# An attention stage on one Trainium2 core: the maxima's small transfers move from SyncE's queue to ScalarE's, and SyncE's order of transfers is rewritten

## The chip, the core and the metric

The kernel runs on one core of a Trainium2 chip. The metric is the device time of one launch in microseconds (us), the median over runs. The core has TensorE (PE), VectorE (DVE), ScalarE (ACT), GpSimd (POOL), SyncE (SP), which here issues every transfer, and 16 DMA engines that all transfers share.

## What is computed

Eight samples of 1024 tokens with 256 channels go through a modulated layer norm and causal attention with 16 heads, and then through a two-layer network with local attention. The reference's core, cut:

```python
h = _layernorm(x) * (1 + ca) + sa
x = x + ga * attention(h, Wq, bq, Wk, bk, Wv, bv, Wp, bp)      # 16 heads of 16 channels, causal softmax
h = _layernorm(x) * (1 + cb) + sb
x = x + gb * two_layers(h, ...)                                # local attention and a gated MLP, twice
```

## The kernel before

Four stages run one after the other: the modulation rows, the attention stage (`attention_stage`, which ends near 1495 us of the span) and twice `layer_stage`. The change touches the attention stage alone.

**Loops.** The attention stage works on one sample after another (`turns` = 8). PE, ACT and DVE each run the same `program`: a "lead" (preparation of sample 0 and its group 0), a "body" in a hardware loop for i = 0 to 6, and a "closing". The 16 heads form four groups of four. A body runs groups 1, 2 and 3 of sample i and then group 0 of sample i + 1. Each group has 12 steps, n = 0 to 11. I write (g, n) for step n of group g.

**A step.** PE fills three PSUM slots (`ring`) in rotation. In each step come scores of head pair 0, a "first pass" unit, the product with V of the step before (`meet_values`), scores of pair 1 and another first-pass unit. A first pass computes raw scores only to find each row's maximum: DVE reduces them (`reduce_unit`, L1050). ACT takes the exponential of the scores (`exponentials`, L728). PE can't fill a slot again before ACT or DVE has read it. So the fill three places behind a score waits for that score's exponential.

**The maxima.** First passes run four steps ahead of their group. When a group's units are done, DVE joins the maxima (L1060), PE transposes them at step 8, ACT writes the rounded part into `m_part` (`maxima_high`, step 8, L742), DVE the remainder (`maxima_low`, step 9, L1065, which signals `max_taken`). Four transfers of 8 KB then carry `m_part` into two extra rows of `q_st` (`pass_maxima`, L530 to L536), and PE waits for them (`max_loaded`) ahead of step 0 of the next group. There are 32 such passes, 128 transfers, all on SP's queue.

**The next sample.** PE, ACT and DVE prepare sample i + 1 inside body i. At (1, 0) PE transposes `xl`, at (1, 1) to (1, 8) it computes two halves each of four matrices of q and k. ACT writes each half's rounded part to `qk_p` (`qk_high`, L717), DVE the remainder (`qk_low`), then SP stores two buffers of `qk_p` in turn to DRAM (`store_parts(j)`, L510) and reads them back in another layout (`load_stacks(g)`, 12 transfers, L523). Matrix j uses buffer j % 2, so ACT's `qk_high` for matrix 2, first due at (1, 5), waits until the store of matrix 0 has landed (`parts_stored`).

**The end of a sample.** At (0, 3) to (0, 7) the attention output is projected and gated. POOL adds it to `x1` (L665), DVE takes the statistics (`x1_statistics`), ACT and DVE form the inverse root, POOL writes `f_t` (L634 to L641) and signals `f_done`. SP stores `x1` (L547) and `f_t` (L573), and once `f_t` has landed it loads the next sample's modulation rows and `x1` (`load_rows`, L540 and L543).

**SP's order.** SP is one queue: what it waits for holds up all that stands behind it. Its order before is written out by hand in `later_groups(a)`: stacks, parts and maxima in the order in which they come due, then `store_x1(a)`, `begin_next(a + 1)` (load of `x` for a + 3, parts 0 and 1 and stacks of group 0 for a + 2), `pass_maxima(2, a + 1)`, and only then the wait for `f_done` with the store of `f_t` and `load_rows(a + 1)`.

Of the kernel before, what the change touches and what calls it, by code (L numbers as in the profile page):

```python
# [17 lines left out]
F32 = mybir.dt.float32  # L18
# [7 lines left out]
P = 128  # L26
B, T, C = 8, 1024, 256
TB = T // P
CK = C // P
NMOD = 6  # L30
# [4 lines left out]
G1 = H1 // 4  # L35
# [224 lines left out]
LAST = G1 - 1  # L260
# [89 lines left out]
def attention_stage(nc, sems, x_in, w_in, b_in, mod_dram, x1_dram, f_dram, parts_unused, max_unused, turns):  # L350

    with ExitStack() as ctx:
# [127 lines left out]
        def has_maxima(mode, g):  # L480
            return mode != "closing" or g < LAST
# [5 lines left out]
        def _(sp):  # L487
# [37 lines left out]
            def scores_are_met(g, i):  # L525
                sp.wait_ge(values_met.sem, values_met.at(i, g * NSTEP))
                sp.sem_inc(stacks_free.sem, 1)

            def pass_maxima(g, a):
                sp.wait_ge(max_taken.sem, max_taken.at(a, g + 1))  # L530
                for r in range(2):
                    for j in range(2):
                        sp.dma_start(q_st[64 * r + KROWS + j:64 * r + KROWS + j + 1, 2 * g:2 * g + 2, :]
                                     .rearrange("j p (b t) -> j (p b) t", t=P).bitcast(F32),
                                     m_part[2 * TB * r:2 * TB * (r + 1), j, :].bitcast(F32))\
                          .then_inc(max_loaded[g].sem, 16)  # L536

            def load_rows(a):
                sp.wait_ge(f_stored.sem, f_stored.at(a, 0))
                sp.dma_start(modb[:, :, :].rearrange("p r c -> p (r c)"), mod_rows(a, 2, NMOD - 1))\  # L540
                  .then_inc(mod_loaded.sem, 16)
                sp.wait_ge(x1_stored.sem, x1_stored.at(a, 0))
                sp.dma_start(x1[:, :, :], rows_of(x_in, a)).then_inc(xr_loaded.sem, 16)  # L543

            def store_x1(a):
                sp.wait_ge(x1_done.sem, x1_done.at(a, 2))
                sp.dma_start(rows_of(x1_dram, a), x1[:, :, :]).then_inc(x1_stored.sem, 16)  # L547

            def begin_next(a):
                load_x(a + 2, (a + 2) % turns)  # L550
                store_parts(0, a + 1)
                store_parts(1, a + 1)
                load_stacks(0, a + 1)

            def later_groups(a, last=False):

                scores_are_met(2, a)
                load_stacks(1, a + 1)
                store_parts(2, a + 1)
                store_parts(3, a + 1)  # L560
                pass_maxima(3, a)
                scores_are_met(3, a)
                load_stacks(2, a + 1)
                pass_maxima(0, a + 1)
                scores_are_met(4, a)
                load_stacks(3, a + 1)
                pass_maxima(1, a + 1)
                store_x1(a)
                if not last:
                    begin_next(a + 1)  # L570
                pass_maxima(2, a + 1)
                sp.wait_ge(f_done.sem, f_done.at(a, 1))
                sp.dma_start(rows_of(f_dram, a), f_t[:, :, :]).then_inc(f_stored.sem, 16)  # L573
                load_rows(a + 1)

            store_parts(0, 0)
            store_parts(1, 0)
            load_stacks(0, 0)
            load_x(1, 1)
            store_parts(2, 0)  # L580
            store_parts(3, 0)
            for g in range(1, G1):
                load_stacks(g, 0)
            pass_maxima(0, 0)
            load_rows(0)
            pass_maxima(1, 0)
            begin_next(0)
            pass_maxima(2, 0)
            with sp.Fori(0, turns - 2) as i:
                later_groups(i)  # L590
            later_groups(turns - 2, last=True)
            pass_maxima(3, turns - 1)
            store_x1(turns - 1)
            sp.wait_ge(end_done, 2)
            sp.dma_start(rows_of(f_dram, turns - 1), f_t[:, :, :]).then_inc(f_stored.sem, 16)
            sp.wait_ge(f_stored.sem, f_stored.at(turns, 0))
            sp.wait_ge(x1_stored.sem, x1_stored.at(turns, 0))
            sp.wait_ge(x_loaded.sem, x_loaded.at(turns, 1))
# [91 lines left out]
        def _(act):  # L690
# [7 lines left out]
            def program(mode, i):  # L698
# [38 lines left out]
                def maxima_high(g, a):  # L737
# [3 lines left out]
                        act.wait_ge(loaded.sem, loaded.at(a, NMAX if other < g else 0))  # L741
                    act.activation(m_part[:, 0, :], misc[0:4 * TB, 0:P], ACT.Copy).then_inc(max_hi.sem, 1)  # L742

                if mode == "lead":
                    inverse_root(act, chain, "x", 0)
                    for c in range(CK):
                        high(("xT", c), xT_hi, 0)
                    for m in MATRICES:
                        for half in range(2):
                            qk_high(("qk", m, half), 0)  # L750
                    inverse_root(act, chain, "x", 1)
                    maxima_high(0, 0)
                    act.wait_ge(lo_split, 1)
                for g, a in groups(mode, i):
                    nxt, nxt_a = (g + 1) % G1, a + (g + 1) // G1
                    for n in range(NSTEP):
                        for pair in range(2):
                            exponentials(g, n, pair, a)
                        if n == 0 and mode != "lead":
                            copy_output((g - 1) % G1, 1, a - (g == 0))  # L760
                        if n == 4:
                            copy_output(g, 0, a)
                        if mode == "body":
                            for what in PREP_AT.get((g, n), []):
                                if what[0] == "xT":
                                    high(what, xT_hi, i + 1)
                                elif what[0] == "qk":
                                    qk_high(what, i + 1)
                            for what in AFTER_AT.get((g, n), []):
                                if what[0] == "yT":  # L770
                                    high(what, yT_hi, i)
                            if (g, n) == (2, 9):
                                inverse_root(act, chain, "x", i + 2)
                            if (g, n) == (0, 11):
                                inverse_root(act, chain, "f", i)
                        if n == 8 and has_maxima(mode, g):
                            maxima_high(nxt, nxt_a)
                if mode == "closing":
                    copy_output(LAST, 1, i)
                    for c in range(CK):  # L780
                        high(("yT", c), yT_hi, i)
                    inverse_root(act, chain, "f", i)
# [200 lines left out]
        def _(dve):  # L983
            def program(mode, i):
# [151 lines left out]
                for g, a in groups(mode, i):  # L1136
                    nxt, nxt_a = (g + 1) % G1, a + (g + 1) // G1
                    for n in range(NSTEP):
# [14 lines left out]
                        if mode == "body":  # L1153
# [16 lines left out]
                                variances("x")  # L1170
                            if (g, n) == (2, 11):
                                nearer("x", i + 2)
                            if (g, n) == (0, 9):
                                x1_statistics(0, i)
                            if (g, n) == (0, 10):
                                step(x1_statistics(1, i))
                                variances("f")
                            if (g, n) == (0, 11):
# [1043 lines left out]
```

## Time and profile before

| | us |
|---|---|
| median of 3 runs | 5310.95 (5303.44 to 5339.98) |
| the profiled execution | 5303.44 |
| its span, first to last instruction | 5301.3 |
| one sample of the attention stage in the steady part | 167 |
| PE busy over the span | 4267.9 (81%) |
| ACT busy over the span | 2595.8 (49%) |

The busy times are averages over four stages with different limits; the change has to be read inside the attention stage, where the pattern of one sample repeats every 167 us. Transfers have two times: how long the issuing queue is held (a row of a timeline) and how long until the data has landed.

### The profile page before, as it was taken

The page shows a single profiled execution, that of the slowest core. Times are in us where ns is not written, and L with a number is a line of the kernel's source. Part 1 is how long each engine was busy: PE and PEld are TensorE (multiplying, and loading weights), DVE is VectorE, ACT ScalarE, POOL GpSimd, SP SyncE. Part 2 cuts the span into 40 slices and gives each one's busy share as a digit, 9 for nine tenths or more (in the row PEclk, how much of TensorE's full clock was granted, in tenths as well). Part 3 has the DMA queues.
Part 4 walks back from the last instruction along what each step waited for, and adds up shares of the span by engine and source line. Part 5 has one row for each costly group of instructions (what it writes and reads, how often), then busy time and mean ns, then how long its engine had stood idle before and what let it go on. Part 6 is the DMA issues. An engine that isn't in the chain of part 4 may idle for free. (4 is left out here: it accounts for less than half of the span.)

```text
span 5301.3 us, 99786 instructions
## 1 busy us (share of the span) xinstructions
PE 4267.9 (81%) x33294; PEld 3108.0 (59%) x33294; DVE 3300.2 (62%) x7541; ACT 2595.8 (49%) x5522; POOL 1867.8 (35%) x1466
## 2 busy tenths in 40 slices
PE   4888988889858878887887878587877878787786
PEld 2454444544346666666666666466666666666665
DVE  5667777677466657575565756375665657566573
ACT  1555555555535445454554545354544545454453
POOL 3123232231134334343333434243433434343343
PEclk6999999999879899898999988798998989899898
DMA  5333444334020000000000000100000000000000
GB/s 133 79 88 78 85 109 108 75 83 100 29 68 14 11 16 11 13 12 12 14 11 16 11 13 14 59 17 20 18 16 22 13 18 16 20 18 16 22 13 19
DMA packets 148566, 200.27 MB, mean 38 GB/s; under 512 B 21709, under 2 KB 122537, under 8 KB 148017
## 3 DMA queue, kind: packets, MB, share of 16 engines
q1 hardware_dynamic: 148016, 193.19, 14.6%
q8 instruction: 315, 5.16, 0.4%
q14 instruction: 235, 1.92, 0.1%
HBM read 116.02 MB, written 67.68 MB: 35 GB/s over the span
## 5 line engine op out<-in xcount | busy, mean ns | idle before, releaser
L1598 POOL TENSOR_TENSOR b_e<-b_e,b_share 128x512 f32<-128x512 f32 (+1 forms) x512 | 534.0, 1043 | 1286.1 <-DVE b_share L2028 1286.1
L1050 DVE TENSOR_REDUCE a_mx<-a_ring 128x2 f32<-128x1024 f32 (+3 forms) x768 | 724.7, 956 | 258.2 <-PE a_ring L882 115.3
L728 ACT ACTIVATE a_e_t<-a_ring 128x1024 f32<-128x1024 f32 (+3 forms) x768 | 613.8, 809 | 541.8 <-PE a_ring L869 382.7
L1699 ACT ACTIVATE b_e<-b_e,b_bias 128x256 f32<-128x256 f32 (+1 forms) x1024 | 498.7, 488 | 615.3 <-DVE b_bias L2008 614.2
L1804 PE MATMUL b_bank_m<-b_h_t_hi,b_w_hi 128*128 128x256 f32 x1584 | 475.6, 300 | 95.8 <-issue 71.9
L1804 PE MATMUL b_bank_p<-b_wqkv_hi,b_turned_hi 128*128 128x512 f32 x768 | 374.8, 488 | 182.9 <-ACT b_qk L1671 137.8
L1804 PE MATMUL b_bank_m<-b_h_t_lo,b_w_hi 128*128 128x256 f32 x1584 | 461.1, 291 | 0.0
L1804 PE MATMUL b_bank_m<-b_h_t_hi,b_w_lo 128*128 128x256 f32 x1584 | 460.7, 291 | 0.0
L2104 DVE SCALAR_TENSOR_TENSOR b_ag<-b_bank_m,b_b_c,b_ag 128x256 f32<-128x256 f32 x396 | 191.4, 483 | 402.2 <-ACT b_ag L1727 397.1
L2008 DVE CUSTOM_DVE_ANT_0 b_e<-b_bank_s,b_mask,b_scale_q 128x256 f32<-128x256 f32 (+1 forms) x1024 | 433.3, 460 | 0.0
L882 PE MATMUL a_ring<-a_k_st,a_q_st 48*128 48x512 f32 (+3 forms) x1536 | 332.6, 430 | 73.9 <-ACT a_e_t L728 41.4
L907 PE MATMUL a_ring<-a_q_st,a_k_st 50*128 50x512 f32 (+3 forms) x1536 | 343.3, 445 | 59.2 <-issue 24.7
L1727 ACT ACTIVATE b_ag<-b_bank_m,b_b_c 128x256 f32<-128x256 f32 x396 | 187.8, 474 | 401.4 <-PE b_bank_m L1804 399.3
L1804 PEld LDWEIGHTS b_bank_m<-b_h_t_hi,b_w_hi 128*128 128x128 f32 x1584 | 317.8, 201 | 112.1 <-issue 104.7
L1863 PE MATMUL b_bank_et<-b_ident,b_e 128*128 128x128 f32 x1920 | 344.9, 304 | 39.7 <-ACT b_e_t L1783 36.2
L1876 PE MATMUL b_bank_ot<-b_e_t,b_v 128*64 128x128 f32 x3840 | 350.7, 303 | 0.0
L924 PE MATMUL a_outp<-a_e_t,a_v_t 128*32 128x512 f32 (+3 forms) x3072 | 341.3, 517 | 10.3 <-ACT a_e_t L728 7.3
L1851 PE MATMUL b_bank_s<-b_k_hi,b_q_hi 64*128 64x256 f32 (+1 forms) x1024 | 202.6, 385 | 178.3 <-DVE b_bias L2008 119.7
L907 PEld LDWEIGHTS a_ring<-a_q_st,a_k_st 50*128 50x128 f32 x1536 | 148.5, 190 | 319.2 <-issue 176.3
L1804 PE MATMUL b_bank_p<-b_wqkv_hi,b_turned_lo 128*128 128x512 f32 x768 | 334.7, 436 | 0.0
L1804 PE MATMUL b_bank_p<-b_wqkv_lo,b_turned_hi 128*128 128x512 f32 x768 | 334.2, 435 | 0.0
L1615 POOL TENSOR_TENSOR b_hid_lo<-b_ag,b_hid_hi 128x768 fp32r<-128x768 f32 x132 | 237.9, 1824 | 268.1 <-ACT b_hid_hi L1735 268.1
(229 smaller groups left out, 10950.2 us busy)
## 6 DMA issues: line engine op xcount, KB each, us to landing
a_q_st<-a_parts_q SPq DMA_DIRECT2D x192, 128.0 KB, 4.9
a_k_st<-a_parts_k SPq DMA_DIRECT2D x192, 128.0 KB, 7.5
b_fl<-f_rows SPq DMA_DIRECT2D x72, 256.0 KB, 4.0
a_parts_q<-a_qk_p SPq DMA_DIRECT2D x16, 1024.0 KB, 6.8
a_parts_k<-a_qk_p SPq DMA_DIRECT2D x16, 1024.0 KB, 7.8
a_xl<-in_L_attn_x SPq DMA_DIRECT2D x9, 1024.0 KB, 5.4
f_rows<-b_fr SPq DMA_DIRECT2D x33, 256.0 KB, 2.1
b_x_l<-x_rows SPq DMA_DIRECT2D x33, 256.0 KB, 3.1
```

The costliest lines, as they stand in the source:

```text
L728: act.activation(e_t[:, step % 2, 2 * pair:2 * pair + 2, 0:cols], slot[:, :].rearrange("p (h t) -> p h t", h=2)[:, :, 0:cols], ACT.Exp).th ...
L882: mm = pe.matmul(slot[:, 512 * r:512 * r + cols], q_st[rows, 2 * g + pair, t * P:(t + 1) * P], k_st[rows, 2 * g + pair, 512 * piece:512 * ...
L907: mm = pe.matmul(slot[:, 512 * r:512 * r + cols], k_st[rows, 2 * g + pair, s * P:(s + 1) * P], q_st[rows, 2 * g + pair, lo:lo + cols], sta ...
L924: mm = pe.matmul(outp[32 * h:32 * h + VW, lo:512], v_t[:, s, 4 * g + h, :], e_t[:, (g * NSTEP + n) % 2, h, 0:512 - lo], start=(s == 0), st ...
L1050: dve.reduce_max(mx[:, g % 2, :, pair, piece, t:t + 1], slot[:, :].rearrange("p (r c) -> p r c", r=2)[:, :, 0:cols], AX.X)\
L1598: pool.tensor_tensor(weights, weights, share[:, pp, :].unsqueeze(2) .broadcast_to([P, 2, 2 * WIN - lo]), ALU.mult).then_inc(e_done.sem, 1)
L1615: pool.tensor_tensor(hid_p[1][:, ms, :], ag[:, ms, 0, :], hid_p[0][:, ms, :].bitcast(F32), ALU.subtract).then_inc(hid_lo.sem, 1)
L1699: ins = act.activation(weights, weights, ACT.Exp, scale=-1.0, bias=bias[:, pp, hh:hh + 1], accum_out=total[:, pp, hh:hh + 1])
L1804: mm = pe.matmul(out, lhs(a), rhs(b), start=(first and j == 0), stop=(last and j == 2))
L1863: mm = pe.transpose(slot[:, at:at + WIN], e[:, pp % E_RING, hh, b * WIN:(b + 1) * WIN], ident[:, :])
L1876: mm = pe.matmul(bank["ot"][D2 * hh:D2 * (hh + 1), p * WIN:(p + 1) * WIN], v[:, u % 3, 2 * p + hh, :], e_t[:, pp % 2, 2 * hh + b, :], star ...
L2008: dve.tensor_tensor_reduce(out=e[:, pp % E_RING, hh, lo:], in0=src[:, lo:2 * WIN], in1=mask[:, int(w > 0 and w % K_RING == 0), lo:], scale ...
```

## The change

It does four things. The four transfers of `pass_maxima` are issued by ACT instead of SP, at step 9 behind the step's exponentials (and, in the lead, right behind `maxima_high`). SP's hand-written order goes: `later_groups`, `begin_next`, `load_rows` and `store_x1` are replaced by one body per sample, in which the stores of `x1` and `f_t` stand last, so that the wait for `f_done` of sample i now stands ahead of the `x` load, the parts and the stacks of sample i + 2. DVE's two `x1_statistics` move one step earlier, from (0, 9) and (0, 10) to (0, 8) and (0, 9). ACT's inverse root for `f` moves from (0, 11) to (0, 10).

```diff
@@ SP @@
-            def pass_maxima(g, a): ...
-            def load_rows(a): ...
-            def later_groups(a, last=False):
-                scores_are_met(2, a)
-                load_stacks(1, a + 1)
-                store_parts(2, a + 1)
-                store_parts(3, a + 1)
-                pass_maxima(3, a)
-                scores_are_met(3, a)
-                load_stacks(2, a + 1)
-                pass_maxima(0, a + 1)
-                scores_are_met(4, a)
-                load_stacks(3, a + 1)
-                pass_maxima(1, a + 1)
-                store_x1(a)
-                if not last:
-                    begin_next(a + 1)
-                pass_maxima(2, a + 1)
-                sp.wait_ge(f_done.sem, f_done.at(a, 1))
-                sp.dma_start(rows_of(f_dram, a), f_t[:, :, :]).then_inc(f_stored.sem, 16)
-                load_rows(a + 1)
+            def body(i, closing=False):
+                sp.wait_ge(f_stored.sem, f_stored.at(i, 0))
+                sp.dma_start(modb[:, :, :].rearrange("p r c -> p (r c)"), mod_rows(i, 2, NMOD - 1))\
+                  .then_inc(mod_loaded.sem, 16)
+                sp.wait_ge(x1_stored.sem, x1_stored.at(i, 0))
+                sp.dma_start(x1[:, :, :], rows_of(x_in, i)).then_inc(xr_loaded.sem, 16)
+                if not closing:
+                    load_x(i + 2, (i + 2) % turns)
+                    store_parts(0, i + 1)
+                    store_parts(1, i + 1)
+                    load_stacks(0, i + 1)
+                    store_parts(2, i + 1)
+                    store_parts(3, i + 1)
+                    for g in range(1, G1):
+                        scores_are_met(g + 1, i)
+                        load_stacks(g, i + 1)
+                sp.wait_ge(x1_done.sem, x1_done.at(i, 2))
+                sp.dma_start(rows_of(x1_dram, i), x1[:, :, :]).then_inc(x1_stored.sem, 16)
+                if closing:
+                    sp.wait_ge(end_done, 2)
+                else:
+                    sp.wait_ge(f_done.sem, f_done.at(i, 1))
+                sp.dma_start(rows_of(f_dram, i), f_t[:, :, :]).then_inc(f_stored.sem, 16)
+            with sp.Fori(0, turns - 1) as i:
+                body(i)
+            body(turns - 1, closing=True)
@@ ACT @@
+                def pass_maxima(g, a):
+                    act.wait_ge(max_taken.sem, max_taken.at(a, g + 1))
+                    for r in range(2):
+                        for j in range(2):
+                            act.dma_start(q_st[64 * r + KROWS + j:64 * r + KROWS + j + 1, 2 * g:2 * g + 2, :]
+                                          .rearrange("j p (b t) -> j (p b) t", t=P).bitcast(F32),
+                                          m_part[2 * TB * r:2 * TB * (r + 1), j, :].bitcast(F32))\
+                               .then_inc(max_loaded[g].sem, 16)
...
                     maxima_high(0, 0)
+                    pass_maxima(0, 0)
...
-                            if (g, n) == (0, 11):
+                            if (g, n) == (0, 10):
                                 inverse_root(act, chain, "f", i)
                         if n == 8 and has_maxima(mode, g):
                             maxima_high(nxt, nxt_a)
+                        if n == 9 and has_maxima(mode, g):
+                            pass_maxima(nxt, nxt_a)
@@ DVE @@
+                            if (g, n) == (0, 8):
+                                x1_statistics(0, i)
                             if (g, n) == (0, 9):
-                                x1_statistics(0, i)
-                            if (g, n) == (0, 10):
                                 step(x1_statistics(1, i))
                                 variances("f")
```

## Rows read from the trace of the kernel before

**Rows 1.** The page's first part: engine, busy time (share of the span), instructions.

```profile
PE 4267.9 (81%) x33294; PEld 3108.0 (59%) x33294; DVE 3300.2 (62%) x7541; ACT 2595.8 (49%) x5522; POOL 1867.8 (35%) x1466
```

**Rows 2.** Windows: PE, PEld, DVE, ACT, POOL busy; clock; DMA; GB/s.

```profile
838.00:1005.00 167.00, 149.75 (x1494) 81.46 (x1492) 119.51 (x182) 89.61 (x124) 47.59 (x25) 0.98 0.42 94
868.50:880.00 11.50, 10.40 (x80) 5.34 (x73) 8.27 (x12) 6.87 (x8) 0.00 (x0) 1.00 0.96 137
```

**Rows 3.** Waits of SP's queue in the attention stage: total, times, longest.

```profile
SPq L533 <- DVE a_m_part L1065: 667.5, 32, 47.4
```

**Rows 4.** Waits of all engines in the attention stage: total, times, longest.

```profile
ACT a_e_t L728 <- PE a_ring L869: 382.7, 322, 9.3
```

**Rows 5.** Timeline of SP over one sample: start, duration, line, transfer, count.

```profile
827.77 2.71 SPq L533 DMA_DIRECT2D a_q_st<-a_m_part  x4
...
844.11 0.40 SPq L502 DMA_DIRECT2D a_xl<-in_L_attn_x  x1
...
855.70 0.37 SPq L510 DMA_DIRECT2D a_parts_q<-a_qk_p  x1
864.24 0.36 SPq L510 DMA_DIRECT2D a_parts_k<-a_qk_p  x1
868.31 2.65 SPq L523 DMA_DIRECT2D a_q_st<-a_parts_q  x6
...
883.90 2.84 SPq L533 DMA_DIRECT2D a_q_st<-a_m_part  x4
886.84 0.52 SPq L573 DMA_DIRECT2D f_rows<-a_f_t  x1
891.58 0.37 SPq L540 DMA_DIRECT2D a_modb<-mod_rows  x1
892.13 0.38 SPq L543 DMA_DIRECT2D a_x<-in_L_attn_x  x1
...
916.37 2.42 SPq L533 DMA_DIRECT2D a_q_st<-a_m_part  x4
...
950.36 2.41 SPq L533 DMA_DIRECT2D a_q_st<-a_m_part  x4
```

**Rows 6.** Timeline of POOL: the last step that makes f.

```profile
850.39 4.57 POOL L641 TENSOR_TENSOR a_f_t<-a_f_t,a_modb 128x2048 f32<-128x2048 f32 x1
```

**Rows 7.** Timeline of ACT: exponentials around step 9; half 0 of matrix 2 (L717).

```profile
827.80 1.36 ACT L728 ACTIVATE a_e_t<-a_ring 128x768 f32<-128x768 f32 x2 [1.33 <-PE a_ring L869]
...
867.45 0.69 ACT L717 ACTIVATE a_qk_p<-a_ring,a_b_qk 128x512 fp32r<-128x512 f32 x1 [1.06 <-PE a_ring L817]
...
884.35 0.60 ACT L728 ACTIVATE a_e_t<-a_ring 128x512 f32<-128x512 f32 x1 [0.33 <-PE a_ring L869]
...
917.50 0.60 ACT L728 ACTIVATE a_e_t<-a_ring 128x512 f32<-128x512 f32 x1
...
952.88 0.60 ACT L728 ACTIVATE a_e_t<-a_ring 128x512 f32<-128x512 f32 x1 [1.68 <-PE a_ring L869]
```

**Rows 8.** Timeline of PE: first passes near step 10; scores after the loop end.

```profile
830.21 0.42 PE L882 MATMUL a_ring<-a_k_st,a_q_st 48*128 48x384 f32 x2
...
837.64 0.80 PE L907 MATMUL a_ring<-a_q_st,a_k_st 50*128 50x512 f32 x2 [4.21 <-issue]
...
885.62 0.42 PE L882 MATMUL a_ring<-a_k_st,a_q_st 48*128 48x384 f32 x2
...
918.82 0.42 PE L882 MATMUL a_ring<-a_k_st,a_q_st 48*128 48x384 f32 x2
```

**Rows 9.** Windows of PE alone: us, busy, granted clock, DMA share, GB/s.

```profile
837.60:840.60 3.00, 2.96 (x24) 0.50 0.04 8
```

**Rows 10.** Tile of the maxima: one issue (ns), and issue to landing.

```profile
L533 SPq DMA_DIRECT2D a_q_st<-a_m_part x128: 503/589/1394, 114.4 to 1415.5; - x128
...
DMA to landing us min/median/max: 1.8/1.9/6.1
```

**Rows 11.** Transfers from 1325 to 1345 us: GB/s in 40 equal slices.

```profile
GB/s 0 0 0 0 0 0 0 0 0 0 0 0 0 33 0 0 17 15 1 17 17 223 350 348 346 350 342 137 0 0 0 0 0 0 0 0 0 0 0 0
```

More of the change, by code:

```diff
@@ L527, in scores_are_met @@
                 sp.sem_inc(stacks_free.sem, 1)
[L529 to L553, printed above, removed]
-            def later_groups(a, last=False):
-                scores_are_met(2, a)
-                load_stacks(1, a + 1)
-                store_parts(2, a + 1)
-                store_parts(3, a + 1)
-                pass_maxima(3, a)
-                scores_are_met(3, a)
-                load_stacks(2, a + 1)
-                pass_maxima(0, a + 1)
-                scores_are_met(4, a)
-                load_stacks(3, a + 1)
-                pass_maxima(1, a + 1)
-                store_x1(a)
-                if not last:
-                    begin_next(a + 1)
-                pass_maxima(2, a + 1)
-                sp.wait_ge(f_done.sem, f_done.at(a, 1))
-                sp.dma_start(rows_of(f_dram, a), f_t[:, :, :]).then_inc(f_stored.sem, 16)
-                load_rows(a + 1)
             store_parts(0, 0)
@@ L581, in _ @@
             store_parts(3, 0)
[L582 to L595, printed above, removed]
+            load_stacks(1, 0)
+            load_stacks(2, 0)
+            load_stacks(LAST, 0)
+            def body(i, closing=False):
[24 more added lines that the diff above has]
+            body(turns - 1, closing=True)
             sp.wait_ge(f_stored.sem, f_stored.at(turns, 0))
```

## The prediction

> **What bounds the kernel now.** I read the page's first part, then windows, then the waits, then the timelines of single queues. PE is busy for 81% of the span [rows 1], but the change touches only the attention stage, so I look at one steady sample there: in 167 us PE is busy for 149.8, DVE for 119.5, ACT for 89.6, the transfers take 0.42 of the 16 engines [rows 2]. PE sets the pace. ACT is idle almost half the time and mostly waits for PE's scores (382.7 us, 322 times) [rows 4]. Yet ACT has little slack in time: PE has three slots, and the first pass three fills behind a score waits for that score's exponential. The view to read is therefore how long an exponential's end precedes the fill that needs it. SP is mostly waiting; at the maxima it waits all 32 times for DVE (667.5 us) [rows 3], so no pass of the maxima is held up by anything else in SP's order. There is nothing to win by passing them from another queue.
>
> **The four issues on ACT.** One issue holds its queue for 0.589 us at the median, so a pass holds it for 2.4 us [rows 10]. On SP that was free. On ACT it stands between the exponentials of step 9 and step 10. SP's issue times tell when DVE had delivered: 827.77, 883.90, 916.37 and 950.36 [rows 5]. ACT can start no earlier:
>
> - Group 0: 827.8 + 2.4 = 830.2. The first exponential of step 10 was the second of the pair at 827.80 and ended at 829.16, so it began at 828.56 [rows 7]: 1.6 us late. PE's dependent first pass began at 830.21 [rows 8], 1.05 after that end. PE loses 0.6.
> - Group 1: 883.9 + 2.4 = 886.3 against 884.35, 1.95 late. That exponential ended at 884.95 and PE's first pass began at 885.62, a slack of 0.67. PE loses 1.3.
> - Group 2: ACT has the inverse root for x to do first, so its issues begin near 917.5 and end near 919.9 against 917.50, 2.4 late; slack 918.82 - 918.10 = 0.7. PE loses 1.7.
> - Group 3: 950.4 + 2.4 = 952.8 against 952.88. PE does V's projection there. Nothing lost.
>
> Sum 3.6 us a sample. The trace shows no issue on ACT's queue. From below the cost is nothing (an issue that only leaves a command behind), from above 32 x 2.4 = 77 us (nothing hidden). I take 3.6, since it is the same instruction for the same transfer. The Trainium skill ("DMA: Bandwidth & Descriptors", section "Anatomy of one DMA") lists a sequencer's dispatch at about 50 ns; by that a pass would hold ACT for an estimated 0.2 us and this term would be nothing. The row of this kernel shows ten times that, though for SP.
>
> **SP's new order.** Before, `x`, both parts and the stacks of group 0 went out ahead of the store of `f_t`: 844.11, 855.70, 864.24, 868.31, then 886.84 [rows 5]. Now SP stands at the wait for `f_done` first. POOL finishes `f_t` at 850.39 + 4.57 = 854.96 [rows 6]. The following chain is then:
>
> - `f_t` stored at 855.1. Before, the modulation rows followed 4.74 us later, once it had landed (886.84 to 891.58) [rows 5]; so now at 859.8.
> - `x1` at 860.4, `x` at 860.9, its modulation rows at 861.5, part 0 at 862.0 (an issue is 0.4 to 0.6) instead of 855.70. Part 1 at 864.3, unchanged, since it was ready only then.
> - Part 0 now stands behind 384 + 1024 + 1024 + 256 KB. A store of 1024 KB flows at 350 GB/s [rows 11]. One alone, part 1 at 864.24, had landed when SP went on at 868.31 [rows 5], 4.07 us, of which 3.0 are the flow, so 1.1 is fixed. Part 0 lands at 859.8 + 1.1 + 3.8 MB / 350 GB/s (10.9) = 871.8.
> - ACT's `qk_high` of matrix 2 needs that buffer and ran at 867.45 [rows 7], in the new kernel at 868.0 (0.6 from group 0). It waits 3.8 us, in order, and all exponentials behind it with it. That is the wait that the old order avoided. With a slack of 0.7 on PE's side PE loses 3.1.
> - PE's clock: after a pause of 4.21 us [rows 8] it was granted at 0.50 (1.2 of 2.4 GHz) for 3.0 us of full work [rows 9], which costs 1.5. I take this 1.5 for the new pause too; the bounds are 0 and 1.5.
>
> From below the whole stall is nothing: with nothing ahead of it part 0 would land at 862.0 + 4.1 = 866.1, in time. From above, if the burst flows like the stacks (137 GB/s) [rows 2], it lands 28 us after 860.9 and PE loses 20 us.
>
> What is late next: part 1 lands near 875, its buffer is wanted by matrix 3 two steps after matrix 2, that is after 876, so no second stall. Stacks of group 0 begin near 875 instead of 868 and are first used at (2, 8), just ahead of the pass at 916.37 [rows 5]. The stack loads and parts 2 and 3 then run into the maxima of group 1, which ACT issues near 889. A pass usually lands in 1.9 us, at most in 6.1 [rows 10]. I take 0.8 of the possible 4.2. The Trainium skill ("DMA: Bandwidth & Descriptors", section "Queues, rings and completion order") says that each DMA engine takes turns between the queues it has work for; by that the maxima, now on a queue of their own, would be spared this 0.8 us, an estimated 5 us in all.
>
> Free of cost: `x1` and its modulation rows arrive some 30 us earlier, but POOL needs them only before the next gating; `x1` is stored earlier; `x` lands near 870, wanted by the statistics of group 2, behind the pass at 883.90 [rows 5]. The statistics and the inverse root one step earlier bring `f_t` forward by a fraction of a microsecond at most, because the last Newton step stays at (0, 11); their cover is DVE's idle time, 47 us a sample [rows 2].
>
> **The sum.** The stall needs an `f_done` of the sample before, so it occurs in bodies 1 to 6, six times: 3.1 + 1.5 + 0.8 + 3.6 = 9.0 us each, 54.0. The issues alone cost 3.6 in body 0, 3.0 in the closing and 0.6 in the lead, 7.2. Against the profiled execution's own time, 5303.44 + 61 = 5365 us. That execution lies 0.14% below the median of the runs shown (5310.95).
>
> **The rivals.**
>
> - Slow burst (0.17). The 3.8 MB flow at the mean of 350 and 137 GB/s, 15.6 us: part 0 lands at 876.5, a stall 4.7 longer, and the maxima of group 1 land as late as 6.1. (4.7 + 3.4) x 6 = 49 more: 5414. For it speaks that reads and writes mix, against it that all are large transfers.
> - Only the issues cost (0.13). Part 0 gets through in time: 5303 + 6 x 3.6 + 7.2 = 5332.
> - Issues on ACT are cheap, the order costs (0.14). ACT then wants the buffer at 867.45: (4.35 - 0.7 + 1.5 + 0.8) x 6 = 36, 5339. This is where the 50 ns of the skill's page would lead.
> - Nothing to measure (0.07). Both are hidden: 5303.
> - Not slower but a little faster (0.04). PE's pause of 4.21 us ahead of step (1, 0) [rows 8], six times, could hang on the chain of `f` at the end of group 0, which the change brings forward. If it vanished and both costs were hidden, 5303 - 25 = 5278. It decides only where the stall on `parts_stored` stays away. Against it: the row puts the pause down to "issue", as at the jump back of a loop, not to any engine.
>
> **How the numbers follow.** The chance that both costs show as worked out is 0.45, with 5345 to 5390 around 5365. The range for 8 in 10 reaches from 5315 to 5430: it leaves out the cases of 5303 and 5278 and the far end of the slow burst. About 1% is what a measurement of this kernel can tell from no change; 1% above the median is 5364, above the profiled time 5356. Somewhat more than half of the main case and the slow burst lie above that, with a little of the others: slower 0.50. The two half cases, no change and the rest of the main one: same 0.46. Faster 0.04, since no case wins 1%.
>
> **What would show it.** ACT's queue with 128 issues near 0.59 us, and the first exponential of step 10 about 2 us later in groups 0 to 2. A wait of ACT at `qk_high` on the store of part 0, six times some 4 us, behind it PE idle and then a clock of 0.5. SP's wait for `f_done` ahead of `x` and part 0. The sample lengthens from 167 to about 176 us, the layer stages stay. The prediction is wrong if `qk_high` of matrix 2 doesn't wait, if ACT's issues overlap its activations, or if the pause before (1, 0) changes.

## The result, and the profile after

The kernel after takes 5482.49 us (median of 4 runs, 5463.68 to 5487.91), the kernel before 5307.19 us beside it (5285.73 to 5339.98). The ratio is 1.0319 with a 95% interval from 1.026 to 1.0378: 175 us slower, where 61 had been forecast. The profiled execution after took 5489.2 us. The layer stages have not changed: the last 3797 us of the span hold nearly the same work (21336 and 21344 matmuls) at a mean clock of 0.90 in both kernels. So all but a few us of it lie in the attention stage.

The page after, first part and the clock over 40 slices, and ACT's own transfer queue (packets, MB, share):

```profile
PE 4421.5 (81%) x33294; PEld 3182.8 (58%) x33294; DVE 3304.6 (60%) x7541; ACT 2602.7 (47%) x5522; POOL 1868.5 (34%) x1466
...
PEclk6788888988867998999989999888989889899998
...
q10 hardware_dynamic: 4096, 1.06, 0.1%
```

PE is busy for 154 us more than in [rows 1], with the same 33294 matmuls. ACT, which got the new work, is busy for 7 us more. So the time didn't go to ACT: matmuls became longer. Windows show where, PE alone (us, busy with the number of matmuls, granted clock, DMA share, GB/s). Each of the first four runs from one group's `maxima_high` to the next one's: group 0 to 1, 1 to 2, 2 to 3, 3 to 0. The fifth and sixth are parts of the second. The seventh is the stretch 1 to 2 of the sample before and the eighth a part of it. The last lies behind the wait for part 0, told below. First after:

```profile
727.30:790.70 63.40, 50.11 (x397) 0.84 0.52 145
790.70:834.30 43.60, 40.05 (x329) 0.69 0.36 74
834.30:880.20 45.90, 41.72 (x343) 0.70 0.22 36
880.20:925.70 45.50, 43.57 (x429) 0.96 0.27 37
790.60:796.70 6.10, 4.34 (x54) 1.00 0.69 271
796.70:824.00 27.30, 27.22 (x198) 0.50 0.42 58
...
605.00:642.70 37.70, 33.69 (x329) 0.86 0.40 79
612.50:622.70 10.20, 10.10 (x72) 0.50 0.62 91
...
975.00:981.00 6.00, 6.00 (x22) 0.50 0.74 115
```

then the same stretches before, 0 to 1, 1 to 2 and 2 to 3:

```profile
825.50:881.30 55.80, 46.23 (x397) 0.94 0.43 111
881.30:914.10 32.80, 29.74 (x330) 1.00 0.73 190
914.10:948.10 34.00, 31.52 (x343) 1.00 0.35 49
```

From group 1 to 2 the same matmuls (329 and 330) take PE 40.05 us instead of 29.74. The stretch is 10.8 us longer, at a mean clock of 0.69 instead of 1.00. The fifth and sixth window cut it in two: 1.00 up to 796.70, and then 27.3 us in which PE worked without a break (27.22) at 0.50, which is 1.2 of 2.4 GHz. Not every sample is like this one. In the sample before, the same stretch is 37.7 us long, and the clock is at 0.50 for 10.2 us of it; over the six samples of the steady part it lasts from 37.6 to 43.7 us. What lies at 796.70 is seen in ACT's timeline and PE's. ACT:

```profile
793.22 2.65 ACTq L718 DMA_DIRECT2D a_q_st<-a_m_part  x4
796.05 1.09 ACT L698 ACTIVATE a_e_t<-a_ring 128x512 f32<-128x512 f32 x2 [2.72 <-issue]
...
965.82 1.03 ACT L698 ACTIVATE a_e_t<-a_ring 128x1024 f32<-128x1024 f32 x1 [1.08 <-PE a_ring L889]
973.47 0.69 ACT L687 ACTIVATE a_qk_p<-a_ring,a_b_qk 128x512 fp32r<-128x512 f32 x1 [6.62 <-DMA a_parts_q<-a_qk_p]
```

PE (the bracket is the idle time before the row and what ended it; the first row is of the sample before):

```profile
611.05 0.44 PE L864 MATMUL a_ring<-a_k_st,a_q_st 48*128 48x384 f32 x2 [1.56 <-ACT a_e_t L698]
...
796.70 0.60 PE L864 MATMUL a_ring<-a_k_st,a_q_st 48*128 48x384 f32 x2 [1.57 <-ACT a_e_t L698]
...
841.70 0.69 PE L864 MATMUL a_ring<-a_k_st,a_q_st 48*128 48x384 f32 x2 [2.52 <-ACT a_e_t L698]
...
932.22 0.45 PE L864 MATMUL a_ring<-a_k_st,a_q_st 48*128 48x384 f32 x2 [1.60 <-ACT a_e_t L698]
...
937.99 0.79 PE L889 MATMUL a_ring<-a_q_st,a_k_st 50*128 50x512 f32 x2 [2.59 <-issue]
...
975.00 0.80 PE L889 MATMUL a_ring<-a_q_st,a_k_st 50*128 50x512 f32 x2 [5.51 <-DVE a_qk_p L1011]
```

ACT's four issues at 793.22 hold it for 2.65 us, the next exponential begins at 796.05, PE's first pass of step 10 at 796.70, after 1.57 us of nothing. In group 2 (841.70) it is 2.52. Those are the pauses that were forecast. The low clock behind them was not. Its length doesn't follow from the pause: behind 1.56 us (611.05) it lasted 10.2 us, behind 1.57 us (796.70) 27.3. SP's new order shows in its own timeline:

```profile
955.52 0.40 SPq L561 DMA_DIRECT2D f_rows<-a_f_t  x1
960.16 0.37 SPq L541 DMA_DIRECT2D a_modb<-mod_rows  x1
960.72 0.39 SPq L544 DMA_DIRECT2D a_x<-in_L_attn_x  x1
961.46 0.37 SPq L502 DMA_DIRECT2D a_xl<-in_L_attn_x  x1
962.02 2.27 SPq L503 DMA_DIRECT2D a_mod_in<-mod_rows  x1
964.42 0.44 SPq L510 DMA_DIRECT2D a_parts_q<-a_qk_p  x1
964.98 0.52 SPq L510 DMA_DIRECT2D a_parts_k<-a_qk_p  x1
975.95 3.63 SPq L523 DMA_DIRECT2D a_q_st<-a_parts_q  x6
```

Part 0 goes out at 964.42, 8.9 us after the store of `f_t`, and only when it has landed can ACT's row at 973.47 run, after 6.62 us of waiting. PE stands until 975.00. The waits of the attention stage (total, times, longest) say the same for all samples, and the tile of the maxima gives the length of an issue and of a landing, which answers to [rows 10]:

```profile
ACT a_e_t L698 <- issue: 51.1, 17, 3.7
...
ACT a_qk_p L687 <- DMA a_parts_q<-a_qk_p: 41.5, 7, 7.0
```

```profile
L718 ACTq DMA_DIRECT2D a_q_st<-a_m_part x128: 510/611/1537, 111.1 to 1589.3; - x128
...
DMA to landing us min/median/max: 1.8/2.2/10.7
```

A table of intervals makes the runs below (e1 to e12) comparable. For each kernel it gives the mean length of the four stretches in us, over samples 1 to 6, between the starts of ACT's copies `a_m_part<-a_misc` (L742 in before), worked out from those 32 rows of its timeline. "3 to 0" is the stretch that leads into the sample, and "sample" is the sum of the four.

| kernel | 0 to 1 | 1 to 2 | 2 to 3 | 3 to 0 | sample | time, ratio [95%] |
|---|---|---|---|---|---|---|
| before | 56.0 | 33.4 | 34.1 | 44.8 | 168.4 | |
| after | 63.0 | 40.1 | 43.6 | 45.0 | 191.7 | +175, 1.0319 [1.026, 1.0378] |
| e1 issues only | 55.7 | 42.3 | 42.3 | 45.0 | 185.3 | +146, 1.0269 [1.0225, 1.0312] |
| e2 order only | 63.1 | 33.5 | 34.1 | 45.1 | 175.9 | +46, 1.0091 [1.0056, 1.0126] |
| e3 statistics only | 56.0 | 33.6 | 34.0 | 44.9 | 168.6 | +5, 1.0014 [0.9995, 1.0033] |
| e4 hold 2.3 | 56.3 | 35.1 | 39.8 | 45.7 | 176.9 | +66, 1.0124 [1.009, 1.0159] |
| e5 spread | 54.9 | 41.8 | 34.5 | 46.9 | 178.1 | +67, 1.0121 [1.0086, 1.0157] |
| e6 half on ACT | 54.9 | 34.7 | 34.3 | 44.8 | 168.7 | +8, 1.0012 [0.9994, 1.0029] |
| e7 issues, filled | 55.4 | 39.7 | 38.2 | 44.6 | 177.9 | +61, 1.0106 [1.0069, 1.0142] |
| e8 order, `x` later | 60.3 | 33.1 | 34.0 | 45.2 | 172.5 | +28, 1.0052 [1.0034, 1.007] |
| e9 hold 2.7 | 56.2 | 40.5 | 45.1 | 45.1 | 186.9 | +125, 1.0224 [1.0188, 1.026] |
| e10 after, filled | 63.6 | 34.3 | 37.9 | 45.0 | 180.8 | +87, 1.0168 [1.0136, 1.0201] |
| e11 unrolled | 52.4 | 32.9 | 34.2 | 44.8 | 164.2 | -31, 0.994 [0.9919, 0.9961] |
| e12 unrolled, filled | 51.8 | 33.2 | 34.2 | 45.4 | 164.5 | -41, 0.9924 [0.9911, 0.9936] |

The times are differences of medians against the kernel before, run beside each (5317.5 for e1 to e4, 5308.7 for e5 to e8, 5311.5 for e9 to e11, 5310.0 for e12). The table covers six of the eight samples; the rest of the extra time lies in the first and the last.

### The profile page after: what moved, and what is told of

Read it like the earlier page. It is cut to its first block and busy times, and to the rows that moved or that the text cites. A ratio compares the mean times of both kernels' runs of the same rounds, so it can differ in the third digit from the quotient of the medians.

```text
span 5487.4 us, 99781 instructions
## 1 busy us (share of the span) xinstructions
PE 4421.5 (81%) x33294; PEld 3182.8 (58%) x33294; DVE 3304.6 (60%) x7541; ACT 2602.7 (47%) x5522; POOL 1868.5 (34%) x1466
## 5 line engine op out<-in xcount | busy, mean ns | idle before, releaser
L864 PE MATMUL a_ring<-a_k_st,a_q_st 48*128 48x512 f32 (+3 forms) x1536 | 367.4, 476 | 101.6 <-ACT a_e_t L698 73.5
L889 PE MATMUL a_ring<-a_q_st,a_k_st 50*128 50x512 f32 (+3 forms) x1536 | 381.9, 496 | 79.5 <-DVE a_qk_p L1011 40.3
L906 PE MATMUL a_outp<-a_e_t,a_v_t 128*32 128x512 f32 (+3 forms) x3072 | 388.3, 584 | 10.1 <-ACT a_e_t L698 7.5
L889 PEld LDWEIGHTS a_ring<-a_q_st,a_k_st 50*128 50x128 f32 x1536 | 170.4, 219 | 366.2 <-issue 192.4
L1845 PE MATMUL b_bank_et<-b_ident,b_e 128*128 128x128 f32 x1920 | 350.1, 307 | 39.3 <-ACT b_e_t L1765 35.6
```

Source lines behind the costliest of these rows:

```text
L864: mm = pe.matmul(slot[:, 512 * r:512 * r + cols], q_st[rows, 2 * g + pair, t * P:(t + 1) * P], k_st[rows, 2 * g + pair, 512 * piece:512 * ...
L889: mm = pe.matmul(slot[:, 512 * r:512 * r + cols], k_st[rows, 2 * g + pair, s * P:(s + 1) * P], q_st[rows, 2 * g + pair, lo:lo + cols], sta ...
L906: mm = pe.matmul(outp[32 * h:32 * h + VW, lo:512], v_t[:, s, 4 * g + h, :], e_t[:, (g * NSTEP + n) % 2, h, 0:512 - lo], start=(s == 0), st ...
L1845: mm = pe.transpose(slot[:, at:at + WIN], e[:, pp % E_RING, hh, b * WIN:(b + 1) * WIN], ident[:, :])
```

## The experiments: which part costs what

**e1, the issues alone.** The maxima go to ACT as in the kernel after. SP keeps its old order without them, and the statistics stay where they were.

```diff
-            def pass_maxima(g, a):            # SP, and all its calls
+                def pass_maxima(g, a):        # ACT, as in the change
...
+                        if n == 9 and has_maxima(mode, g):
+                            pass_maxima(nxt, nxt_a)
```

> The kernel before, with one part of the change: ACT issues the maxima's transfers at step 9, SP keeps its old order without them, the statistics stay where they were. Theory A (the issues cost most, by way of the clock): in the changed kernel PE paused 1.6 to 1.7 us behind a pass and its granted clock then fell to 0.50 for several us, so this part alone costs some 16 us a sample, 110 to 130 us in all: about 5425 us. Theory B (SP's order costs most, the issues only what I predicted, 3.6 us a sample): about 5335 us.

Measured: 5463.8 us, +146, more than the 5425 expected. This is the main cost. Windows of PE, the stretch 1 to 2 of one sample and of the next:

```profile
400.00:445.10 45.10, 38.99 (x329) 0.70 0.56 135
584.50:623.80 39.30, 32.67 (x329) 0.87 0.60 155
```

The same 329 matmuls take 38.99 us of PE in the one and 32.67 in the other, by how long the clock stays low. A stretch varies in this way from 39.3 to 46.2 us.

One thing comes on top in this run. PE waits for maxima that landed late, 15.7 us over 7 waits; in the kernel after there is one such wait, 4.8 us, in the lead. PE's timeline has one of them:

```profile
595.08 0.79 PE L902 MATMUL a_ring<-a_q_st,a_k_st 50*128 50x512 f32 x2 [2.41 <-DMA a_q_st<-a_m_part]
```

ACT had issued these maxima at 587.05, and SP the load of `x1`, 1024 KB, at 588.59. Before, one queue issued both, and the load came 8.2 us behind the maxima (883.90 and 892.13 in [rows 5]). That the load is what made them late is argued from these times; no run was made for it.

**e2, the order alone.** The store of `f_t` and `load_rows` go ahead of `begin_next`, and the maxima stay on SP.

```diff
                 store_x1(a)
-                if not last:
-                    begin_next(a + 1)
-                pass_maxima(2, a + 1)
                 sp.wait_ge(f_done.sem, f_done.at(a, 1))
                 sp.dma_start(rows_of(f_dram, a), f_t[:, :, :]).then_inc(f_stored.sem, 16)
                 load_rows(a + 1)
+                if not last:
+                    begin_next(a + 1)
+                pass_maxima(2, a + 1)
```

> The kernel before, with only SP's order changed: the store of f_t with its wait for f_done, and load_rows, stand ahead of begin_next; the maxima stay on SP. Theory A: ACT waits some 6 us at qk_high of matrix 2 in six samples, PE about 5 us with 2 to 4 us of low clock behind it, 8 to 9 us each: about 5360 us. Theory B: this part carries most of the 175 us: about 5450 us.

Measured: 5363.12 us, +46. Nearly all of it lies in 0 to 1, 7.1 us a sample. ACT's timeline has the wait (38.8 us over 7 waits in all):

```profile
722.90 0.69 ACT L717 ACTIVATE a_qk_p<-a_ring,a_b_qk 128x512 fp32r<-128x512 f32 x1 [6.04 <-DMA a_parts_q<-a_qk_p]
```

**e3, statistics and inverse root alone**, one step earlier.

```diff
-                            if (g, n) == (0, 11):
+                            if (g, n) == (0, 10):
                                 inverse_root(act, chain, "f", i)
...
-                            if (g, n) == (0, 9):
+                            if (g, n) == (0, 8):
                                 x1_statistics(0, i)
```

> The kernel before, with only DVE's two statistics and ACT's inverse root for f one step earlier. Both theories: nothing within 0.3%, about 5307 us. A gain of 25 us would mean that PE's pause ahead of step (1, 0) hangs on f's chain after all.

Measured: 5322.79 us, +5, not told from no change. The three parts add up to 146 + 46 + 5 = 197 us, and the whole costs 175. The gap of 22 us is within the intervals of e1 and of the kernel after, so whether the parts interact can't be told; e1's waits for late maxima could account for much of it. What there is to explain is 146 where some 30 had been worked out.

## The experiments: why issues on ACT cost so much

**e4, the hold without the transfers.** The maxima stay on SP. ACT instead makes three copies into a spare buffer that nobody reads, 2.3 us, at the place of the issues.

```diff
+                        if n == 9 and has_maxima(mode, g):
+                            for at, w in zip((0, 4, 8), (4, 4, 1)):
+                                act.activation(spare[:, at * C:(at + w) * C], w_hi[:, 0, 0:w, :].bitcast(F32)
+                                               .rearrange("p w c -> p (w c)"), ACT.Copy)
```

> The kernel before, with no transfer moved: at step 9, where the changed kernel issues the maxima, ACT makes three copies (1024, 1024 and 256 columns, about 2.3 us) into a spare tile that nobody reads. Theory A (what counts is that ACT is held, whatever holds it): close to the first run, about 5400 us. Rival C (the cost is in the transfers themselves, on a second queue): no more than 5335 us.

Measured: 5383.05 us, +66, with no transfer moved. PE's timeline in group 1 and group 2 of one sample, then the windows of both stretches:

```profile
749.56 0.44 PE L887 MATMUL a_ring<-a_k_st,a_q_st 48*128 48x384 f32 x2 [0.94 <-ACT a_e_t L729]
...
783.85 0.44 PE L887 MATMUL a_ring<-a_k_st,a_q_st 48*128 48x384 f32 x2 [1.27 <-ACT a_e_t L729]
```

```profile
744.20:777.70 33.50, 29.68 (x329) 1.00 0.65 187
777.70:816.70 39.00, 35.37 (x343) 0.87 0.28 42
```

After 0.94 us of nothing the clock stays at 1.00 (so it did in five of six samples; in the sixth it fell behind the same 0.94 us, and the stretch came to 42.9 us). After 1.27 us it falls, and the stretch is 5 us longer than before; it fell in all six samples. So holding ACT is enough, and the cost follows how long PE stands.

**e9, held longer.** The same with the last copy two blocks wider, 2.7 us in all.

```diff
-                            for at, w in zip((0, 4, 8), (4, 4, 1)):
+                            for at, w in zip((0, 4, 8), (4, 4, 3)):
```

> As the fourth run (copies on ACT at step 9 in place of the issues), with the third copy 768 instead of 256 columns, about 2.7 us in all, the time that four issues take on ACT. In the fourth run PE's pause was 0.94 us in group 1, where the clock mostly stayed, and 1.27 us in group 2, where it fell. Theory A: pauses of about 1.4 and 1.7 us, the clock falls in both groups, and the time is that of the first run, about 5450 us. Rival C (a second queue of transfers has a cost of its own): it stays near the fourth run, about 5400 us.

Measured: 5436.18 us, +125. 0.4 us more, at some 30 places, is at most 13 us of work, and it cost 59. PE's timeline and windows in one sample, group 1 and group 2:

```profile
957.83 0.44 PE L887 MATMUL a_ring<-a_k_st,a_q_st 48*128 48x384 f32 x2 [1.37 <-ACT a_e_t L729]
...
996.67 0.69 PE L887 MATMUL a_ring<-a_k_st,a_q_st 48*128 48x384 f32 x2 [1.70 <-ACT a_e_t L729]
```

```profile
952.00:990.10 38.10, 33.91 (x329) 0.87 0.61 164
990.10:1035.10 45.00, 41.68 (x341) 0.70 0.24 37
```

Now the clock falls in both groups of every sample. Behind the 1.37 us of group 1 it stays low for some 10 us in three samples and for 24 to 27 us in the other three, which is why 1 to 2 is 38 us long in some and 43 in others. This is most of e1's +146, from copies alone.

**e6, two of the four issues on ACT**, two left on SP.

```diff
-                for r in range(2):
+                for r in range(1, 2):         # SP
...
+                    for r in range(1):        # ACT, at step 9
```

> The kernel before, with two of the four issues of each pass on ACT at step 9 and two left on SP. ACT is held for about 1.2 to 1.5 us. Theory A: PE's pause stays under the 0.94 us that left the clock alone in the run with copies, about 5325 us, much less than half of the loss. Rival D (loss in proportion to the issues): half of 146 us, about 5390 us.

Measured: 5316.87 us, +8, not told from no change. ACT's timeline and the window of the stretch:

```profile
882.57 1.44 ACTq L748 DMA_DIRECT2D a_q_st<-a_m_part  x2
```

```profile
880.00:913.40 33.40, 29.83 (x329) 1.00 0.67 187
```

ACT is held for 1.44 us, PE stands for 0.37, the clock stays (one stretch 1 to 2 of six still came to 41.9 us; there PE had stood for 0.74 us for maxima that landed late). Half of the issues cost about a twentieth of what all four do. So it isn't ACT's issuing as such, or the second queue as such, that costs.

**e7, all four on ACT, and PE kept busy.** In steps (1, 10) and (2, 10) PE makes 12 transposes that nobody reads, just where it would stand.

```diff
                         scores(g, n, 1, a)
+                        if n == 10 and g in (1, 2) and has_maxima(mode, g):
+                            pe.wait_ge(max_taken.sem, max_taken.at(nxt_a, nxt + 1))
+                            for _ in range(12):
+                                pe.transpose(misc[:, 0:P], ident[:, :], ident[:, :])
```

> As the first run, with 12 transposes of the identity on PE (about 1.6 us, result read by nobody) at step 10 of groups 1 and 2, just ahead of the first pass that waits for ACT's exponential. ACT's issues and the delay stay as they are, only PE isn't idle. Theory A: the clock stays at 1.00 in groups 2 and 3 and only the pauses themselves remain, some 2 x 1.6 us a sample: about 5345 us. Rival F (the delay on ACT costs, not the clock): 5460 us or more.

Measured: 5369.99 us, +61: work added to PE takes 85 us off e1. Windows of PE in a sample, 1 to 2 and 2 to 3:

```profile
210.30:245.60 35.30, 31.17 (x341) 1.00 0.48 107
245.60:281.90 36.30, 33.03 (x355) 1.00 0.31 46
```

Where it took hold, a stretch is 35 to 36 us long at 1.00. The expected 5345 was missed: in some samples the clock still fell, later, where PE waited for maxima that landed late (18.2 us over 7 waits), and in two stretches 2 to 3, where PE still stood for 1.12 and 1.34 us behind the transposes.

**e10, the same filler in the kernel after**, by the same lines.

```diff
+                            for _ in range(12):
+                                pe.transpose(misc[:, 0:P], ident[:, :], ident[:, :])
```

> The changed kernel as a whole, with the 12 transposes on PE of the seventh run. If the two causes are separate, the filler takes off what it took off the first run, 94 us: about 5390 us. If the order's stall already brings the clock down by itself in groups 1 and 2, it takes off less than half: over 5435 us.

Measured: 5398.73 us, +87, so half of the change's own cost is undone by transposes that compute nothing. Group 1 to 2 is back from 40.1 to 34.3 us, with the clock at 1.00 in all six samples, and 2 to 3 from 43.6 to 37.9. There the clock fell in one sample, behind a pause of 1.28 us that was left; in another PE stood for longer and it held:

```profile
1156.53 0.44 PE L864 MATMUL a_ring<-a_k_st,a_q_st 48*128 48x384 f32 x2 [1.44 <-ACT a_e_t L698]
```

**e5, the issues spread.** One issue behind each exponential of steps 9 to 11, so that no pause is longer than one issue.

```diff
                             exponentials(g, n, pair, a)
+                            k = 2 * n + pair - 19
+                            if 0 <= k < 4 and has_maxima(mode, g):
+                                pass_one(nxt, nxt_a, k)
```

> As the first run (only the issues moved to ACT), but the four issues stand singly behind four exponentials: (9, pair 1), (10, 0), (10, 1) and (11, 0). ACT issues as much in all. Theory A (a long pause of PE brings the clock down, and that costs): no pause over 0.9 us, the clock stays at 1.00 in groups 1 and 2, about 5330 us. Rival D (the total time on ACT, or the second queue, costs): about 5460 us as in the first run.

Measured: 5375.94 us, +67. The expected 5330 was missed, since the last transfer now leaves so late that PE waits for it at the start of every group, 58.4 us over 32 waits. The longest are of this kind, in PE's timeline:

```profile
741.00 0.79 PE L904 MATMUL a_ring<-a_q_st,a_k_st 50*128 50x512 f32 x2 [3.87 <-DMA a_q_st<-a_m_part]
```

The pause moved from step 10 to step 0. In 2 to 3 it is gone (34.5 us), in 1 to 2 the clock falls behind the new one (41.8).

## The experiments: the order, and the pause at the loop's end

**e8, the order with `x` behind the parts.** e2 with one line moved, which takes 1024 KB and the modulation rows from ahead of part 0.

```diff
-                load_x(a + 2, (a + 2) % turns)
                 store_parts(0, a + 1)
                 store_parts(1, a + 1)
+                load_x(a + 2, (a + 2) % turns)
```

> As the second run (only SP's order changed), but the load of x and its modulation rows stand behind the stores of parts 0 and 1. Part 0 then has 1.4 MB ahead of it instead of 2.75. Theory G (part 0 is late because it stands behind a burst): it lands 3.5 to 5 us earlier, ACT's wait at qk_high shrinks from 6 to 2 us, and the loss of 46 us falls to 20 or less: about 5335 us. Rival H (the wait for f_done alone makes it late): 5360 us as before.

Measured: 5336.74 us, +28. ACT's wait falls from 6.04 to 4.33 us in the rows looked at (to 2 had been expected), 27.2 us over 7 in all, and 0 to 1 from 63.1 to 60.3. The order's cost follows the landing of part 0.

**e11, the kernel before with its loop over samples written out** on PE, ACT and DVE.

```diff
-            with eng.Fori(0, turns - 1) as i:
+            for i in range(turns - 1):
                 program("body", i)
```

> The kernel before, with the seven bodies of PE, ACT and DVE written out one after the other instead of looped; the order of all work is the same. If PE's pause of 4.2 us ahead of step (1, 0) is the jump back of the loop, it goes in all six places and with it the 8 us of low clock behind it (some 4 us lost each): 6 x 8 = 48 us faster, about 5260 us. If it hangs on f's chain or if straight code has to be fetched just as slowly: no change, about 5307 us.

Measured: 5280.88 us, -31. PE's pause of 4.21 us [rows 8] had been laid to the jump back by its row. Without the jump it is gone from the waits (24.7 us over 6), with the chain of `f` as it was. What is left there are waits for DVE, 0.91 and 0.69 us, and a low clock, in the second window. The expected 5260 was missed for this reason: the pause went, but most of the low clock did not go with it. It falls here near two short pauses, so the pause of 4.21 us isn't needed for it:

```profile
812.80:865.00 52.20, 46.87 (x395) 0.93 0.47 117
821.00:827.50 6.50, 5.80 (x34) 0.51 0.12 39
```

**e12, e11 with seven transposes** on PE ahead of the scores of (0, 11).

```diff
+                        if (g, n) == (0, 11):
+                            pe.wait_ge(max_taken.sem, max_taken.at(nxt_a, nxt + 1))
+                            for _ in range(7):
+                                pe.transpose(misc[:, 0:P], ident[:, :], ident[:, :])
```

> The unrolled kernel of the eleventh run, with 7 transposes of the identity on PE (about 0.9 us, result read by nobody) just ahead of step (0, 11), where PE pauses 0.91 us for DVE. There the clock still fell to 0.50 for some 6 us at the start of each body. Theory A (PE's pauses bring it down): it stays at 1.00, some 3 us a sample gained, 20 us in all: about 5260 us. If the filler doesn't change the clock: 5281 us, or a few us more for the added work.

Measured: 5269.21 us, -41, the lowest time of all. But its interval overlaps e11's, and the samples of the table are no shorter (164.5 us against 164.2), so a gain from these seven transposes isn't shown. The window that answers to e11's first has a somewhat higher clock:

```profile
806.90:858.30 51.40, 46.65 (x402) 0.97 0.46 119
```

## Why the prediction was wrong

- **The hold of ACT** was nearly right: 0.611 us an issue against the 0.589 taken from SP, 2.65 us a pass in the row shown against 2.4. The Trainium skill ("DMA: Bandwidth & Descriptors", section "Anatomy of one DMA — SWDGE (gpsimd) path") lists about 50 ns for a sequencer's dispatch, in a table of transfers that GpSimd issues. ACT's row here measures twelve times that, and the measurement decides. The rival that rested on cheap issues falls with e1.
- **PE's pauses** were forecast at 1.3 and 1.7 us for groups 1 and 2 and measured at 1.57 and 2.52, with nothing in group 3 as forecast. In group 0 PE stood for 1.60 us (932.22) instead of the 0.6, but the pause at the jump fell from 4.21 [rows 8] to 2.59 us, so it cost nothing (0 to 1 is 55.7 us in e1 and 56.2 in e9, 56.0 before). A change of that pause was one of the prediction's own signs of being wrong.
- **The clock behind these pauses is the step that failed.** The prediction charged a low clock only behind the stall at `qk_high`, 1.5 us by [rows 9], and none behind the pauses at step 10. So "the four issues on ACT" came to 3.6 us a sample. Measured, stretches 1 to 2 and 2 to 3 of the kernel after are 6.7 + 9.5 = 16.2 us longer; over the six samples, PE's idle time is 2.6 of that (0.9 + 1.7), less than the two new pauses, since they take the place of some waits that were there before. The other 13.6 us are the same matmuls taking longer at the low clock. e9 shows that a held ACT is enough for it, e4 and e6 that it mostly doesn't come with a pause of 0.94 or 0.37 us, e7 and e10 that it mostly goes when PE has work there. A pause of 4.21 us stood in the rows, and its cost behind it was worked out, but the new pauses of 1.3 and 1.7 us were charged with their length alone. That the clock would hold behind them was read from no row. The 3.0 us of [rows 9] are the length of that window and not of the low clock, which is at 0.50 throughout a longer one:

```profile
837.60:842.80 5.20, 5.16 (x32) 0.50 0.02 5
```

- **The order** had the right place and the right cause, and was sized too small: 4.6 us a sample forecast (3.1 stall, 1.5 clock), 7.0 measured from group 0 to 1 (7.1 in e2). Part 0 left SP 8.9 us after the store of `f_t`, not 6.9, since the issue of `mod_in` behind two large transfers took 2.27 us (962.02) and not some 0.5. It was there 9.05 us after its issue, sooner than the 9.8 forecast. The buffer was wanted 11.6 us after the store of `f_t`, not 12.9: by 967.1 the first half of matrix 2 was done on PE and ACT was free. PE stood for 5.51 us instead of 3.1. The clock was at 0.50 for 6.0 us behind it (975.00 to 981.00). Over the six samples of e2, this stretch has 4.1 us more of idle PE than before and 2.9 us more of busy PE, for the same matmuls. So both terms were too small, the stall (3.1) and the clock (1.5), the latter in part because of the short window of [rows 9].
- **The collision of the maxima of group 1** with parts and stacks, 0.8 us, was not there in e2 (33.5 against 33.4 us from 1 to 2). The slow burst falls too, as part 0 landed sooner after its issue than forecast.
- **The gain from the chain of `f`** falls: e3 gives none, and e11 shows that the pause was the loop's. The Trainium skill ("Runtime: NRT & Kernel Launch", section "Instruction fetch mechanics") says that a taken branch to a place outside the part of the program at hand stalls the engine until that place is fetched, and that kernels prefer full unrolling for this reason. The traces agree that the jump stalls PE: 4.21 us with the loop, nothing without, and 31 us less for the kernel. That the stall is the fetching they don't show.
- **The sum.** With the low clock put in, the forecast's own steps give for samples 1 to 6 the 16.2 of the issues and the 7.0 of the order, 23.2 us, and the table has 191.7 - 168.4 = 23.3. Six of them are 140 us, of the 186 between the two profiled executions. Of the rest, 28 us lie in sample 0, whose stretches 1 to 2 and 2 to 3 alone are 22 us longer, and some 20 in the last sample and behind it, where the cause stays open.
- **The chances.** "Same" had 0.46, and the range ended at 5430. Both followed from the 3.6 us. The range had no room for a clock that stays low, though the price of a clock at half was in [rows 9].

**Open.** Why the clock comes back after some 6 us in one place, after 10 in another and after 27 in a third, with PE at full work in all, no run settles; nor whether one pause brings it down or that pause together with the shorter ones near it. Nor do they show why some passes of the maxima from ACT land as late as 10.7 us after their issue (6.1 before). The Trainium skill ("DMA: Bandwidth & Descriptors", section "Queues, rings and completion order") has each DMA engine take turns between its queues; the median did stay near where it was, 2.2 against 1.9 us, but the longest grew. Of the kernel after with the parts ahead of `x` no run was made.

## What to carry to other kernels

Where one engine sets the pace, price a pause of it twice: its length, and what the engine's clock does behind it. Look in the trace at how long each existing pause is and at the windows behind it, and if a new pause is longer than all those behind which the clock held, bound the cost by the whole stretch at the low clock. A transfer's issue is work of the engine that makes it, so leave it on a queue that only waits; and large transfers put ahead of one that frees a buffer cost its whole delay.

## What the runs showed of the hardware

- The length of a pause alone didn't decide what the clock did. A pause of 1.57 us of PE was followed by 27.3 us at 1.2 GHz, one of 1.56 us in the sample before by 10.2 us, and one of 5.51 us by 6.0 us. The Trainium skill ("TensorE: Matmul & The Clock Gate", section "A second HAM failure mode: psum-queue depth-cycling") tells of a kernel in which PE idles briefly between groups of matmuls so often that the clock swings between its two levels. The traces agree that short idle times can do it: here the clock fell behind pauses of 1.27 to 2.70 us at step 10 of a group, with one exception, 1.44 us in e10.
- An issue was held for longer with two large transfers just ahead of it: `mod_in`'s took 2.27 us at 962.02 and 2.74 in the sample before, while those next to it took 0.4. In the kernel before, with one large transfer ahead, it took 0.44.
- Twelve transposes, 1.5 us of PE for no result, gave back 85 us in e7 and 88 in e10.
- The jump back of a loop went with a pause of PE of 4.1 us on average (24.7 over 6), and writing the loops out took 31 us off the kernel.
